# Four staging tiles for ternary weights, the third weight's mean split over two stages, and tail transposes placed anew, in an eight-core transformer layer

**Trace summary.** How to read it: one execution, slowest core, us unless ns; L and a number is a source line. 1 busy time by engine, 2 the same in 40 slices (tenths; PEclk the granted TensorE clock), 3 DMA queues, 4 the chain that set the end, 5 groups by cost and what they waited for, 6 DMA issues and landing times.

```text
span 1836.1 us, 29948 instructions; the slowest of 8 cores (1812.8 to 1836.1 us)
## 1 busy us (share of the span) xinstructions
PE 1674.7 (91%) x10156; PEld 793.6 (43%) x10156; DVE 1027.5 (56%) x1670; ACT 718.5 (39%) x956; POOL 226.0 (12%) x339
## 2 busy tenths in 40 slices
PE   4789988888888997987999999999999999999997
PEld 2344443344444443433444444444444444444443
DVE  6567744655443666757767765444444444444443
ACT  3356667788998232450220401222222222222221
POOL 2000024322121111111111210000000000000000
PEclk9899977899999998998999999999999999999999
DMA  9758686643476579886575677000000000000100
GB/s 193 184 160 248 207 196 149 165 138 116 119 169 145 154 222 314 288 275 206 177 224 183 205 237 270 7 29 29 29 29 29 29 30 29 29 29 29 41 24 35
DMA packets 82166, 246.73 MB, mean 134 GB/s; under 512 B 10713, under 2 KB 27225, under 8 KB 79074
## 3 DMA queue, kind: packets, MB, share of 16 engines
q1 hardware_dynamic: 60146, 156.72, 27.4%
q0 software_dynamic: 14384, 58.73, 12.6%
q10 hardware_dynamic: 7488, 29.36, 4.7%
HBM read 216.44 MB, written 53.50 MB: 147 GB/s over the span
## 4 chain that ended last, share of the span: by engine, by line
PE 60%; DMA 16%; DVE 14%; issue 6%; ACT 1%; SPq 1%; POOL 1%; DVEq 1%; ACTq 0%; POOLq 0%
PE p_g L706 12%; PE p_u L706 12%; PE p_d L719 12%; DMA scr_w<-c_wq 8%; PE p_mlp L673 5%; PE p_h L607 3%; PE p_ac L542 3%; PE p_st L515 3%; PE p_hj L449 3%; PE p_trd L423 2%; PE p_mi L567 2%; PE p_hj L467 2%; DMA b_qt<-scr_q 2%; DMA a_wst<-wut 2%; DMA a_xt<-x 2%
## 5 line engine op out<-in xcount | busy, mean ns | idle before, releaser
L1162 ACT ACTIVATE b_pt<-p_st,a_bneg 128x1024 bf16<-128x1024 f32 (+1 forms) x288 | 289.0, 1071 | 51.4 <-PE p_st L515 48.5
L1038 DVE SCALAR_TENSOR_TENSOR d_h<-p_u,g_dcu,d_sg 128x512 f32<-128x512 f32 x128 | 95.9, 750 | 324.7 <-PE p_u L706 323.9
L706 PE MATMUL p_g<-d_wg,d_xqt 128*128 128x512 fp8e4 x1024 | 242.7, 380 | 4.4 <-ACT d_xqt L1227 4.4
L706 PE MATMUL p_u<-d_wu,d_xqt 128*128 128x512 fp8e4 x1024 | 242.8, 380 | 0.0
L719 PE MATMUL p_d<-d_wd,d_hqt 128*128 128x512 fp8e4 x1024 | 231.1, 379 | 0.9 <-ACT d_hqt L1227 0.9
L607 PE MATMUL p_h<-c_xn2t,c_w1b 128*128 128x512 bf16 x1024 | 226.8, 381 | 5.4 <-ACT c_h1t L1194 5.4
L673 PE MATMUL p_mlp<-c_w2b,c_h1t 128*128 128x512 bf16 x1024 | 229.2, 385 | 1.1 <-ACT c_h1t L1194 1.1
L1248 ACT ACTIVATE d_sg<-p_g,g_dcg 128x512 f32<-128x512 f32 x128 | 88.0, 687 | 310.5 <-PE p_g L706 310.5
L1194 ACT ACTIVATE c_h1t<-p_h,c_cols 128x512 bf16<-128x512 f32 x128 | 86.4, 686 | 270.1 <-PE p_h L607 266.0
L673 PEld LDWEIGHTS p_mlp<-c_w2b,c_h1t 128*128 128x128 bf16 x1024 | 101.7, 99 | 127.1 <-issue 10.1
L542 PE MATMUL p_ac<-a_KV,b_pt 128*128 128x65 bf16 x2176 | 130.2, 203 | 27.8 <-DVE b_an L873 19.7
(11 more groups left out here) (141 smaller groups left out, 1683.9 us busy)
## 6 DMA issues: line engine op xcount, KB each, us to landing
a_wst<-wgt SPq DMA_DIRECT2D x32, 512.0 KB, 5.0
a_wst<-wut SPq DMA_DIRECT2D x32, 512.0 KB, 5.3
c_wst<-wgt SPq DMA_DIRECT2D x32, 512.0 KB, 6.4
c_wmc<-wdt ACTq DMA_DIRECT2D x32, 512.0 KB, 7.1
c_wst<-wut SPq DMA_DIRECT2D x32, 512.0 KB, 5.3
c_wst<-wdt SPq DMA_DIRECT2D x32, 512.0 KB, 4.4
scr_w<-c_wq POOLq DMA_DIRECT2D x96, 128.0 KB, 5.0
b_xt<-x SPq DMA_DIRECT2D x16, 512.0 KB, 4.4
```

The source lines that it names most:

```text
L706: mm = pe.matmul(p[n % 2][:], s_xqt[t % 2][:, k * 128:(k + 1) * 128], w8[:, k * INNER + oc * 512:k * INNER + (oc + 1) * 512], start=(k == ...
L1038: v.scalar_tensor_tensor(h[:, oc * 512:(oc + 1) * 512], p_u[n % 2][:], s_dcu[:, t:t + 1], s_sg[n % 2][:], ALU.mult, ALU.mult).then_inc(d_h, 1)
L1162: a.activation(s_pt[n % 4][:].rearrange("p (s q) -> p s q", s=2)[:, :, lo:512], p_st[n % 2][:].rearrange("p (s q) -> p s q", s=2)[:, :, lo ...
```

**Timings so far.**

| what | value |
| --- | --- |
| measured time, median of 3 | 1844.15 us |
| the profiled execution's own time, and its span | 1837.64 us, 1836.1 us |
| spans of the 8 cores | 1812.8 to 1836.1 us |
| TensorE busy with matmuls | 1674.7 us (91%) |
| VectorE, ScalarE, GpSimd busy | 1027.5, 718.5, 226.0 us |
| DMA share of 16 engines, 700 to 800 us | 0.89, at 295 GB/s |
| DMA share, 900 to 950 us | 0.68, at 205 GB/s |
| one ternary tile on VectorE, three operations | 0.75, 0.80 and 0.69 us |
| 64 matmuls of W2, no idle time before / after the 13 us wait | 13.98 / 15.83 us |
| 13 ternary tiles ahead of the first `c_evac`, 664.96 to 712.85 us | 3.7 us each |
| TensorE idle before row tile 10 (chunk 2) | 2.37 us |
| mean of one `wm_tile` reduction on VectorE | 1.21 us |
| mean granted TensorE clock | 0.96 |

**Reference program.**

```python
# x: 2048 x 1024 per core; 16 heads of 64; inner width 4096
x = layernorm(x + attn_layer(x))      # attn_layer: LN, QKV, rope, causal attention, Wo,
                                      #             LN, gelu(h @ W1 + b1) @ W2 + b2, residuals
x = layernorm(x + bitffn(x))

def _weight_quant(w):                 # one scale for a whole 1024 x 4096 weight
    scale = 1.0 / jnp.clip(jnp.mean(jnp.abs(w)), 1e-05)
    return jnp.clip(jnp.round(w * scale), -1.0, 1.0) / scale
def _act_quant(x):                    # one scale per row
    scale = 127.0 / jnp.clip(jnp.max(jnp.abs(x), axis=-1, keepdims=True), 1e-05)
    return jnp.clip(jnp.round(x * scale), -128.0, 127.0) / scale
gate = silu(_act_quant(x) @ _weight_quant(w_gate).T)
up = _act_quant(x) @ _weight_quant(w_up).T
out = _act_quant(gate * up) @ _weight_quant(w_down).T
```

**Modification.** It gives the fp8 staging four tiles and four store semaphores in place of two. It sums the first 12 of the third weight's 32 tiles in attention (in the tiles and the loop that serve the first two weights, now two per pair from pair 16 to 31), and the other 20 on ScalarE in C: 10 after chunk 0 and 10 in chunk 1, one every three gelus in place of one every two. It moves the tail transposes of row tiles 11 to 15 and the output projections to later W1 blocks, the third weight's partial sum from before row tile 6 to before row tile 5, and the first transpose of stage D from after the last row tile of W2 into its middle, with its ScalarE copy ahead of the wait for that row tile.

```diff
--- before.py
+++ after.py
@@ -192,6 +192,7 @@
     stC = ExitStack()
     sb("c_gap", [128, 8 * KVW - 32 * DM], BF16, stC)
     s_xqc = sb("c_xqc", [128, DM], BF16, stC)
+    s_wq82 = sb("c_wq82", [128, 1024], F8, stC)
     sb("c_pad", [128, (nc.sbuf_bytes_remaining - left_at_wst) // 2], BF16, stC)
     s_wst = [sb(f"c_wst{i}", [128, 1024], F32, stC) for i in range(2)]
     s_h1t = sb("c_h1t", [128, NIC * 512], BF16, stC)
@@ -199,6 +200,8 @@
     s_x01 = [sb(f"c_x01{i}", [128, DM], F32, stC) for i in range(2)]
     s_wmc = [sb(f"c_wmc{i}", [128, DM], F32, stC) for i in range(2)]
     s_wst.append(sb("c_wst2", [128, 1024], F32, stC))
+    sb("c_pad2", [128, 8 * 512], BF16, stC)
+    s_wq8 += [s_wq82, sb("c_wq83", [128, 1024], F8, stC)]
     p_h = [ps(f"p_h{i}", [128, 512], F32, stC) for i in range(4)]
     p_mlp = [ps(f"p_mlp{i}", [128, 1024], F32, stC) for i in range(2)]
     stC.close()
@@ -259,7 +262,7 @@
     c_var = sem("c_var"); c_rs = sem("c_rs"); c_x2 = sem("c_x2"); c_q = sem("c_q")
     x2_st = [sem(f"x2_st{i}") for i in range(2)]; xq_st = sem("xq_st")
     q_ld = [sem(f"q_ld{i}") for i in range(3)]; q_1 = sem("q_1"); q_3 = sem("q_3")
-    q_st = [sem(f"q_st{i}") for i in range(2)]
+    q_st = [sem(f"q_st{i}") for i in range(4)]
     g8_ld = [sem(f"g8_ld{i}") for i in range(2)]; u8_ld = [sem(f"u8_ld{i}") for i in range(2)]
     d8_ld = [sem(f"d8_ld{i}") for i in range(4)]
     dq_ld = [sem(f"dq_ld{i}") for i in range(2)]; dx_ld = [sem(f"dx_ld{i}") for i in range(2)]
@@ -332,8 +335,10 @@
         _bias = [("bd", 3), ("bc", 3), ("bias", 3)]
     a_order += _bias
 
-    _w = iter(range(WM_A, 64))
-    wm_pairs = {_p: [next(_w) for _ in range(1 if _p < 24 else 2)] for _p in range(8, 30)}
+    WM_B = 76
+    _w = iter(range(WM_A, WM_B))
+    wm_pairs = {_p: [next(_w) for _ in range(1 if _p < 16 else 2)]
+                for _p in range(8, 32)}
 
     def x_slot(t):
         return (0, 1, 2, 3)[t] if t < 4 else t % 2
@@ -383,8 +388,8 @@
 
 
 
-    tail_x = {3: 11, 8: 12, 11: 13, 14: 14, 17: 15}
-    tail_out = {4: 24, 5: 25, 6: 26, 7: 27, 9: 28, 10: 29, 12: 30, 13: 31}
+    tail_x = {4: 11, 9: 12, 12: 13, 16: 14, 20: 15}
+    tail_out = {4: 24, 5: 25, 7: 26, 8: 27, 10: 28, 11: 29, 13: 30, 14: 31}
     c_order = []
     _w = iter(range(96))
     c_order += [("tev", 31), ("wmt", 0), ("ln", 11), ("xe", 11)]
@@ -401,7 +406,7 @@
         for _t in range(4 * _c, 4 * _c + 4):
             if _c < 3:
                 c_order += [("wq", next(_w)) for _ in range(2)]
-            if _t == 6:
+            if _t == 5:
                 c_order.append(("wds", 0))
             c_order.append(("evac", _t))
             if _t == 6:
...
@@ -665,6 +680,8 @@
                               s_b2r[:, h2 * 512:(h2 + 1) * 512], start=True, stop=False,
                               skip_group_check=True)
                 for ic in range(NIC):
+                    if t == 15 and ic == 16:
+                        d_trx(0)
                     if t == 0 and ic % 8 == 0:
                         pe.wait_ge(w2_ld[ic // 8], 32)
                     if qs == 0 and (ic == 0 or ic > 28):
...
@@ -723,9 +730,7 @@
             if g == 3:
                 mm.then_inc(d_dn, 1)
 
-        pe.wait_ge(c_gel, 128)
         pe.wait_ge(c_q, 15)
-        d_trx(0)
         for t in range(NT + 1):
             if t < NT:
                 if t:
@@ -955,7 +960,7 @@
             v.wait_ge(wm_done, 1)
 
         def wd_partial():
-            v.wait_ge(wd_red, 32)
+            v.wait_ge(wd_red, 20)
             chained(v.tensor_reduce(s_tiny[:, 4:5], s_wac[:, 64:96], AX.X, ALU.add))
             v.tensor_copy(s_wac[:, 2:3], s_tiny[:, 4:5]).then_inc(wd_sum, 1)
 
@@ -974,9 +979,9 @@
             v.wait_ge(q_ld[n % 3], 16 * (n // 3 + 1))
             chained(v.tensor_scalar(ws[:], ws[:], s_wcol[:, 3 + w:4 + w], MAGIC, ALU.mult, ALU.add))
             chained(v.tensor_scalar(ws[:], ws[:], MAGIC - 1.0, MAGIC + 1.0, ALU.max, ALU.min))
-            if n >= 2:
-                v.wait_ge(q_st[n % 2], 16 * (n // 2))
-            v.tensor_scalar(s_wq8[n % 2][:], ws[:], MAGIC, None, ALU.subtract,
+            if n >= 4:
+                v.wait_ge(q_st[n % 4], 16 * (n // 4))
+            v.tensor_scalar(s_wq8[n % 4][:], ws[:], MAGIC, None, ALU.subtract,
                             saturate=False).then_inc(q_3, 1)
 
         def c_evac(t):
@@ -1170,13 +1175,13 @@
         def wd_load(j):
             if j >= 2:
                 a.wait_ge(wd_red, j - 1)
-            a.dma_start(out=s_wmc[j % 2][:], in_=wtile(2, j)).then_inc(wd_ld[j % 2], 16)
+            a.dma_start(out=s_wmc[j % 2][:], in_=wtile(2, 12 + j)).then_inc(wd_ld[j % 2], 16)
 
         def wd_tile(j):
             a.wait_ge(wd_ld[j % 2], 16 * (j // 2 + 1))
             a.activation(s_wmc[j % 2][:], s_wmc[j % 2][:], AF.Abs,
-                         accum_out=s_wac[:, 64 + j:65 + j]).then_inc(wd_red, 1)
-            if j + 2 < 32:
+                         accum_out=s_wac[:, WM_B + j:WM_B + 1 + j]).then_inc(wd_red, 1)
+            if j + 2 < 20:
                 wd_load(j + 2)
 
         for c in range(4):
@@ -1193,19 +1198,19 @@
                 a.wait_ge(c_w1, n + 1)
                 a.activation(s_h1t[:, ic * 512:(ic + 1) * 512], p_h[n % 4][:], AF.Gelu,
                              bias=s_b1c[:, ic:ic + 1]).then_inc(c_gel, 1)
-                if c == 1 and ic % 2:
-                    wd_tile(16 + ic // 2)
+                if c == 1 and ic % 3 == 2:
+                    wd_tile(10 + ic // 3)
             if c == 0:
                 a.wait_ge(xs_st, 16 * 12)
                 wd_load(0)
                 wd_load(1)
-                for j in range(16):
+                for j in range(10):
                     wd_tile(j)
 
 
         a.wait_ge(c_w1, 128)
-        for i in range(2):
-            a.wait_ge(q_st[i], 16 * 48)
+        for i in range(4):
+            a.wait_ge(q_st[i], 16 * 24)
         for k in range(8):
             ks = slice(k * INNER, (k + 1) * INNER)
             a.dma_start(out=s_wg8[:, ks].bitcast(BF16),
@@ -1214,6 +1219,17 @@
             ks = slice(k * INNER, (k + 1) * INNER)
             a.dma_start(out=s_wu8[:, ks].bitcast(BF16),
                         in_=scr_w8[1][:, ks].bitcast(BF16)).then_inc(u8_ld[k // 4], 16)
+        def d_ev(use, dst):
+            m = d_no[use]
+            a.wait_ge(d_tp, m + 1)
+            a.activation(dst, p_trd[m % 2][:], AF.Copy).then_inc(d_tc, 1)
+
+        def d_evx(t):
+            if t >= 2:
+                a.wait_ge(d_u, 8 * (t - 1))
+            d_ev(("x", t), s_xqt[t % 2][:])
+
+        d_evx(0)
         a.wait_ge(c_w2, 16)
         for i in range(4):
             ks = slice(i * 8 * DM, (i + 1) * 8 * DM)
...
@@ -1382,7 +1387,7 @@
                 b_store(t)
                 b_load_x(t + 2)
             for j in wm_pairs.get(pair, ()):
-                if j + 2 < 64:
+                if j + 2 < WM_B:
                     wm_load(j + 2)
             if pair >= 19 and pair % 2:
                 b_store_x((pair - 11) // 2)
@@ -1398,7 +1403,7 @@
                 sp.wait_ge(c_q, t - 1)
             sp.dma_start(out=s_x01[t % 2][:], in_=rows(scr_x01, t)).then_inc(c01_ld[t % 2], 16)
 
-        sp.wait_ge(wm_red, 64)
+        sp.wait_ge(wm_red, WM_B)
         for i in range(3):
             wst_load(i)
         for kind, i in c_order:
@@ -1527,7 +1532,7 @@
             elif kind == "wq":
                 g.wait_ge(q_3, i + 1)
                 g.dma_start(out=scr_w8[i // 32][:, (i % 32) * 1024:(i % 32 + 1) * 1024],
-                            in_=s_wq8[i % 2][:]).then_inc(q_st[i % 2], 16)
+                            in_=s_wq8[i % 4][:]).then_inc(q_st[i % 4], 16)
             elif kind == "evac":
                 g.wait_ge(c_var, i + 1)
                 g.tensor_tensor(s_mv[:, 2:3], s_mv[:, 1:2], s_negh[:, 0:1], ALU.pow).then_inc(c_rs, 1)
```

More of the change, by code:

```diff
@@ L591, in b_turn_x, with d_bank, d_trx @@
             transpose8(p_tb, s_xn2).then_inc(tb_full, 1)
+        def d_bank(use):
+            m = d_no[use]
+            if m >= 2:
+                pe.wait_ge(d_tc, m - 1)
+            return p_trd[m % 2]
+        def d_trx(t):
+            pe.wait_ge(dq_ld[t % 2], 16 * (t // 2 + 1))
+            transpose8(d_bank(("x", t)), s_xq[t % 2]).then_inc(d_tp, 1)
         def c_up(c, ic):
@@ L681, in pe_prog @@
                               skip_group_check=True).then_inc(wd_tot, 1)
[L684 to L692, removed]
         def d_trh(t, g):
@@ L1216, in act_prog @@
                         in_=scr_w8[1][:, ks].bitcast(BF16)).then_inc(u8_ld[k // 4], 16)
[L1217 to L1221, removed]
         def d_ev(use, dst):
@@ L1232, in d_evx @@
             d_ev(("x", t), s_xqt[t % 2][:])
+        d_evx(0)
+        a.wait_ge(c_w2, 16)
+        for i in range(4):
+            ks = slice(i * 8 * DM, (i + 1) * 8 * DM)
+            a.dma_start(out=s_wd8[:, ks].bitcast(BF16),
+                        in_=scr_w8[2][:, ks].bitcast(BF16)).then_inc(d8_ld[i], 16)
         def d_evh(t, g):
```

(1 more changed line is left out.)

**Forecast.** TensorE was taken to bound the kernel, waiting in the MLP for VectorE's late fixed-order work. The terms 6 + 15 + 13 - 3 made 31 us, so 1813 us was predicted, with a range of 1798 to 1831 us.

**Effect.** Run time went down by 1.2%.

The changed kernel takes 1822.11 us (median) where the kernel before took 1850.4 us in the same runs. The ratio is 0.9877, with a 95% interval of 0.9848 to 0.9907. The two medians are over all eleven executions of each kernel, and the ratio only over those in which no die ran longer at a lower clock. Of the 1844.15 us measured before the change, the ratio makes 22.7 us less (17 to 28 us). The profiled execution took 1820.46 us; its slowest core, core 4, has a span of 1818.9 us (the eight cores: 1795.7 to 1818.9 us).

The account below looks back on a forecast made before the run.

Parts of the forecast that it names:

- Loads then set the pace, at (6.4 + 2.24) / 3 = 2.9 us a tile: MLP with four staging tiles: 6.4 us load into one of three tiles plus 2.24 us operations; chunk 0 showed 3.7 us.
- Chunk 0 gives back 6 us, since the DMA engines are busy: Before row tile 2: 13 ternary tiles give back about 6 of 13.01 us, not 10, with DMA engines 0.89 busy.
- The tail transposes placed later save TensorE 6 us, which only lengthens its next wait: Ahead of row tile 2: later tail transposes save TensorE some 6 us, which only makes the wait there longer.
- Chunk 1 gives 15 us: 21 tiles at 0.6 to 0.8 us less cover row tile 6's 10.51 us wait; fewer means remove 5.4 us gelu waits.
- The third weight's sum, chunk 2, the wait before the last stage, and the slower clock give 13 us more: Waits of 3.31, 2.37 and 3.07 us and the slower clock behind those gaps add about 13 us of gain.
- the 3.07 us before the first gate block: TensorE's wait before stage D, the last stage, counted as a gain within the 13 us.
- the 3.31 us for the sum: TensorE's wait in the MLP for the third weight's sum, counted as a gain within the 13 us.
- the 2.37 us in chunk 2: Wait in chunk 2 of the MLP, read from the table and counted as a gain within the 13 us.
- Twelve more tiles in attention cost 3 us: Attention: twelve more tiles read while W2 loads; VectorE waits for such tiles, TensorE once lost 3.26 us; 3 us charged.
- The stall that the prediction feared in the last pairs: Last two attention pairs: late mean tiles stall normalization, ternary tiles stay at 3.7 us, kernel takes 1856 us; slower given 0.03.

**Why the prediction was right, and one of its terms wrong.**

**The main cause.** The kernel got 22.7 us faster mainly because VectorE no longer waits for the stores of its ternary tiles. With two fp8 staging tiles it waited 71.6 us for them in the MLP on the median core, with four not at all. It does that work in one fixed order with the evacuation of W2's row tiles, which TensorE waits for, so its delays reach the end. With everything of the change kept but the staging back at two tiles, the kernel took 1.003 (0.9965 to 1.0094) of the time before, and the MLP up to the fourth gate block of the last stage 534.9 us, where the whole change takes 506.3 us and the kernel before took 532.3 us (these and the figures below are medians of the eight cores where no core is named). Of those 28.7 us, 7.9 us come at the end of W2, where the early transpose waits for a late load; the kernel before has no such wait, so some 21 us are the staging's own.

**The four staging tiles do not give it all alone.** Put alone into the kernel before, they took 13.1 us off that stretch, half of the 26.0 us. VectorE then waited 32.7 us for its loads, a ternary tile in chunk 1 took 3.23 us in place of 3.52, and TensorE's waits for gelus rose from 3.7 to 11.5 us. The mean tiles that ScalarE loads and VectorE's faster ternary tiles slow each other's loads. In chunk 1 a ternary load took 7.4 us to land with both (the mean of 21 loads), 6.1 us in the kernel before, where VectorE is slower, and 5.9 us with the whole change, where ScalarE loads fewer mean tiles. With the whole change but all mean tiles left in the MLP it was 7.1 us. DMA issues in chunk 1, first four staging tiles alone (core 3, 770 to 839 us), then the whole change (core 4, 768 to 830 us):

```profile
c_wst<-wut SPq DMA_DIRECT2D x15, 512.0 KB, 7.3
c_wmc<-wdt ACTq DMA_DIRECT2D x14, 512.0 KB, 7.4
...
c_wst<-wut SPq DMA_DIRECT2D x13, 512.0 KB, 5.4
c_wmc<-wdt ACTq DMA_DIRECT2D x7, 512.0 KB, 6.3
```

Sending twelve mean tiles to attention is what takes the gelu waits away: without it the whole change was 6.8 us slower in the stretch, with 6.1 us of gelu waits where there are none. The other 6.1 us (26.0 less 13.1 and 6.8) belong to no single part: the tail placement is worth 1.6 us and the early transpose nothing when undone alone. How much the earlier sum of the third weight gives by itself was not run.

**Loads then set the pace, at (6.4 + 2.24) / 3 = 2.9 us a tile.** The mechanism is right, and the exact match in part luck. After the change a tile took 2.91 us in chunk 1, but the loads there took 5.9 us in the mean to land, as over half of them read the second weight (a median of 5.3 us against 6.4 over the whole MLP); with 5.9 us the same sum gives 2.7 us. With four staging tiles alone it gives (7.4 + 2.24) / 3 = 3.2 us, and 3.23 us were measured. The idle time on VectorE's timeline (core 4, in chunk 1) stands before the first operation on a loaded tile and no longer before the write of `c_wq`:

```profile
780.99 0.75 DVE L980 TENSOR_SCALAR c_wst<-c_wst,g_wcol 128x1024 f32<-128x1024 f32 x1 [0.84 <-DMA c_wst<-wgt]
781.85 0.69 DVE L981 TENSOR_SCALAR c_wst<-c_wst 128x1024 f32<-128x1024 f32 x1
782.72 0.69 DVE L984 TENSOR_SCALAR c_wq<-c_wst 128x1024 fp8e4<-128x1024 f32 x1 [0.17 <-DVE c_wst L981]
...
789.62 0.75 DVE L980 TENSOR_SCALAR c_wst<-c_wst,g_wcol 128x1024 f32<-128x1024 f32 x1 [3.29 <-DMA c_wst<-wgt]
```

**Chunk 0 gives back 6 us, since the DMA engines are busy.** Right in size: a tile there took 3.14 us and not 2.9, and from the first W1 block to row tile 2 it was 115.8 us in place of 123.0, 7.2 us less. The DMA engines were busier there than in chunk 1 (a share of 0.93 from 655 to 712 us against 0.85 from 768 to 830 us on core 4); that this is what slowed the tiles was not isolated.

**The tail transposes placed later save TensorE 6 us, which only lengthens its next wait.** Right. They took 8.0 us off the stretch to row tile 0: 5.5 to 6.0 us of waits before two transposes, and the slower clock behind the longer one. With the placement of before, that clock was 0.84 on core 6 in the 16 us behind the wait, and 1.00 after them. The wait before row tile 2 grew, from 12.8 to 13.8 us. With their placement undone, 8.2 us were lost ahead of row tile 0 and 8.6 us won back before row tile 2.

**Chunk 1 gives 15 us.** Nearly: from row tile 2 to 6 it was 117.6 us in place of 130.3, 12.7 us. The gelu waits went (3.7 us), and the wait before row tile 6 shrank from 10.0 to 2.4 us and did not go.

**The third weight's sum, chunk 2, the wait before the last stage, and the slower clock give 13 us more.** This is the step that failed. From row tile 6 to 12 the kernel won 5.5 us (4.9 and 0.6), and from row tile 15 to the fourth gate block it lost 1.2 us (29.9 to 31.1), so 4.3 and not 13. Four things were overlooked. First, the 3.07 us before the first gate block were counted as a gain, with the slow clock behind them. But the third gate block needs the buffer that VectorE's `d_h` frees, and VectorE starts on `d_h` only after the evacuation of row tile 15, some 10 us after W2 ends. Started without a wait, TensorE stood 4.36 us before the third block on all eight cores, and its clock fell there instead (a gate block of 3.41 us in place of 1.89). With the transpose put back, row tile 15 to the fourth gate block took 30.2 us in place of 31.1. Second, of the 3.31 us for the sum 1.81 us came back as the wait for its result ahead of chunk 2. Third, the wait before row tile 2 stayed, and the slower clock behind it with it: that row tile takes 15.88 us after the change, too (15.83 before, 13.98 without a wait). Fourth, the 2.37 us in chunk 2 stood on core 7, the slowest; on five of the eight cores that wait was nothing. The evacuation that the third block waited for, on VectorE of the kernel after, core 4:

```profile
1101.06 1.22 DVE L991 TENSOR_TENSOR c_x<-c_x,p_mlp 128x1024 f32<-128x1024 f32 x1 [4.74 <-PE p_mlp L690]
...
1109.79 1.22 DVE L1012 TENSOR_SCALAR c_xqc<-p_mlp 128x1024 bf16<-128x1024 f32 x1 [0.17 <-DVE p_mlp L1009]
1111.26 1.41 DVE L1043 SCALAR_TENSOR_TENSOR d_h<-p_u,g_dcu,d_sg 128x512 f32<-128x512 f32 x2 [0.24 <-DVE c_xqc L1012]
```

W2 is done with row tile 15 at 1101 us. VectorE begins on `d_h` at 1111.26 us, and the third gate block starts 0.9 us later, at 1112.15 us. What the clock did is in the stretches before and behind that wait (core 4; PE, PEld, DVE, ACT and POOL busy, the granted clock, DMA share, GB/s):

```profile
1090.00:1108.00 18.00, 17.74 (x88) 8.11 (x87) 10.70 (x20) 3.68 (x4) 2.53 (x5) 1.00 0.44 168
1112.00:1116.00 4.00, 3.85 (x11) 1.44 (x12) 1.89 (x3) 0.28 (x1) 0.10 (x1) 0.57 0.92 383
```

The granted clock is 1.00 in the first stretch and 0.57 in the second, near the lower of the two levels (1.2 of 2.4 GHz).

**Twelve more tiles in attention cost 3 us.** Too much: attention took 342.9 us in place of 343.1 on the median core, and 341.7 us with the twelve tiles left in the MLP, so about 1 us, inside the scatter of the kernels. The stall that the prediction feared in the last pairs didn't come, and the ternary tiles did not stay at 3.7 us.

**The sum.** 6 + 15 + 13 - 3 was 31 us. The same terms measure 7.2 + 12.7 + 4.3 + 0.2, which is 24.4 us by the medians of the single stretches; the whole stretch of the MLP shows 26.0 us by its medians and 23.1 us by its means, and the times 22.7 us (17 to 28). The range of 1798 to 1831 us held; the forecast of 31 us is above the interval, and nearly all of the miss is the 13 us that were 4.3.

**What to carry to other kernels.**

When an engine in the background works in one fixed order with something the bottleneck waits for, its waits count as the bottleneck's. First give it enough store buffers that a store has landed before its buffer comes round again, and then see which load takes the wait over. Savings on the bottleneck ahead of such a join only lengthen the wait there, so price the join by both of its sides. And before you count a wait at a stage's start as a gain, look one use of the buffers further: here the third block waited for the same VectorE work that the first one's wait had covered.

**What the runs showed of the hardware.**

A store of 128 KB from GpSimd's queue took a median of 5.2 us from issue to landing after the change, as long as many a load of 512 KB (5.1 to 6.4 us) in the same profile. DMA issues of the kernel after, core 4 (size, median us to landing):

```profile
c_wst<-wdt SPq DMA_DIRECT2D x32, 512.0 KB, 5.1
scr_w<-c_wq POOLq DMA_DIRECT2D x96, 128.0 KB, 5.2
...
scr_x<-c_x POOLq DMA_DIRECT2D x16, 512.0 KB, 3.7
...
scr_xq<-c_xqc POOLq DMA_DIRECT2D x16, 256.0 KB, 2.4
```

Stores of 256 and 512 KB from the same queue took 2.4 and 3.7 us. So the store's time is hardly one of bytes, and a second pair of small tiles hid it. The Trainium skill, page "DMA: Bandwidth & Descriptors", section "Anatomy of one DMA — SWDGE (gpsimd) path", puts a fixed cost of about 2.0 us on such a transfer, most of it the receipt of the last write, and from its fit the estimate for 128 KB is 2.3 us. The trace agrees with that only for the quickest of the 96 stores, at 2.0 us, and not for their median of 5.2 us; the longest took 8.9 us. What makes these stores slower than larger ones of the same queue was not isolated.
